# DLRM tower, batch 512: last two looked-up tables multiplied in sample halves, transposes of early gathers placed later, b2 added by one float32r matmul

## The chip, the cores and the metric

The kernel runs on one core of one Trainium2 chip. The metric is the device time of one execution in microseconds, as the median of several runs. Times inside an execution come from one profiled execution.

## The reference, cut to what matters

```python
e = jnp.stack([tbl_0[ids[:, 0]], ..., tbl_25[ids[:, 25]]], axis=1)      # 512 samples, 26 tables, 128 wide
combined = jnp.concatenate([dense[:, None, :], e], axis=1)              # 27 features of 128 for each sample
z = jnp.einsum('bfd,bgd->bfg', combined, combined)                      # 27 x 27 products for each sample
h = jnp.concatenate([dense, z[:, iu, ju], dense], axis=1)               # pairs f < g: 351, and dense twice
h = jnp.maximum(h @ W_top1 + b_top1, 0.0)                               # 607 -> 512
h = jnp.maximum(h @ W_top2 + b_top2, 0.0)                               # 512 -> 256
y = h @ W_top3                                                          # 256 -> 1
```

All data are float32.

## The kernel before, in words

The samples are worked on in four tiles of 128. Everything ends up in `et`, which holds the 27 features of each sample with the 128 embedding elements on the partitions. There are two ways into it.

**Twelve tables by one-hot products.** Twelve tables of at most 1024 rows are loaded whole (`raw`, five slots). Each is cut into 8 chunks of 128 rows. DVE writes, for every chunk, a 128 x 512 matrix of ones and zeros that says which sample wants which row (`onehots`, L560). To keep float32 exactness the table is split into a float32r part and a rest: ACT writes `tab_hi` (`split`, L500), DVE writes `tab_lo` (L547), each for half a table, so 24 splits for 12 tables. PE multiplies both parts by the one-hot matrix (L403 and L405), 96 chunks with two matmuls of 512 columns each, in the PSUM banks 6 and 7 in turn. A finished table is copied to `et` (`copy_onehot`, L506 on ACT, L590 on DVE). DVE may be `OH_SLOTS` one-hot matrices ahead of PE, and 6 split halves may be alive.

**Fourteen tables by gathers.** POOL issues 56 indirect DMAs (L371), one for each table and tile, in 16 groups of 3 or 4 (groups 0 to 3 belong to tile 0, 4 to 7 to tile 1, and so on). PE transposes the group (`group`, L415), ACT or DVE copies it to `et` (L515, L594). Ten groups can wait in `gathered`.

**Then, for each tile t**: `gram` multiplies the features of each sample with themselves (L435 for tile 0, two samples at once, 128 matmul records; L439 for the others, 256 records). `evac` (L525, L604) and `select` (L614) bring the pairs into `g_sb`, in four parts s; a `select` of a part waits for its `evac`. `mlp1` (L456) makes the 512 hidden values in four blocks c, `relu` (L534) takes them out, `bias2` (L465) puts b2 into the bank of the second layer as a product of the identity with `b2_bc`, `mlp2` (L473) adds the second layer, and DVE closes with relu, the product with W_top3 and the sum (L619). `gram` of tile t needs `select` of tile t - 2; `mlp1` of tile t needs all four `select` of tile t.

**Order.** Each engine runs through a list written out by hand (`PE_ORDER`, `ACT_ORDER`, `DVE_ORDER`); an engine never passes an instruction that waits. SP issues the loads in program order. Load number i of the ids (from i = 4 on) waits until the one-hot matrices of table i - 4 are written, and what stands behind it waits too:

```python
            load_ids(NOH - 1)
            for k in range(max(NOH - 7, 0), KT):
                load_w1(k)
            sp.dma_start(w1_sb[:, KT, :], w1d[:, 0, :]).then_inc(wd_in, 16)
            load_piece(NOH)
            sp.dma_start(w2_sb[:, :, :], w2).then_inc(w2_in, 16)
            sp.dma_start(b1_sb[:, :], b1_t).then_inc(small_in, 16)
            sp.dma_start(w3_bc[:, :], w3[0, :].partition_broadcast(P)).then_inc(small_in, 16)
            sp.dma_start(b2_bc[:, :], b2[0, :].partition_broadcast(P)).then_inc(small_in, 16)
```

So b2, the last load, is issued behind the ids of the last table, which wait for 64 one-hot matrices.

## Time and profile before

| | us |
|---|---|
| median of 3 runs | 119.74 (118.23 to 121.43) |
| profiled execution, its own time | 116.58 |
| its span, first to last instruction | 114.8 |
| last one-hot matrix written by DVE | 63.8 |
| first gram matmul | 66.7 |
| last matmul ends | 112.4 |

The profiled execution is 1.8 us longer than its span and 3.2 us shorter than the median of the runs. PE is busy in 87% of the span, DVE in 71%, ACT in 54%, POOL in 60%. The mean granted clock of TensorE is 0.984.

### The profile page before, as it was taken

To read this page: it belongs to the slowest core of one execution; us is meant where nothing else is said; L and a number is where in the kernel's file an instruction comes from. 1 tells how busy PE (TensorE), PEld (TensorE's weight loads), DVE (VectorE), ACT (ScalarE), POOL (GpSimd) and SP (SyncE) were. 2 spreads that over 40 slices of the span, in tenths; PEclk is the share of its full clock that TensorE was granted. 3 is DMA by queue.
4 is the path that set the end of the run, shared out by engine and by line. 5 is a ranking of instruction groups with operands and counts; after the bars stand their busy time and mean duration, and the time that the engine had idled before them with its cause. 6 is when DMAs were issued, how large, how long until landed. Compare 5 with 4: busy or idle time off the path is not lost.

```text
span 114.8 us, 3369 instructions
## 1 busy us (share of the span) xinstructions
...
## 2 busy tenths in 40 slices
...
DMA packets 7135, 16.00 MB, mean 139 GB/s; under 512 B 1872, under 2 KB 2128, under 8 KB 7120
## 3 DMA queue, kind: packets, MB, share of 16 engines
...
q14 instruction: 4, 0.03, 0.1%
HBM read 15.78 MB, written 0.00 MB: 138 GB/s over the span
## 4 chain that ended last, share of the span: by engine, by line
PE 41%; POOL 31%; issue 10%; DMA 7%; ACT 5%; DVE 3%; DVEq 0%
POOL gathered L371 31%; PE acc L456 15%; DMA gathered<-in_tbl,ids_i 5%; PE acc L439 5%; ACT g_sb L525 5%; PE acc L405 5%; PE acc L403 5%; PE acc L473 5%; PE acc L435 4%; PE acc L415 3%; DVE g_sb L614 2%; DMA ids_i<-in_ids 2%; DVE et L590 1%; PE acc L465 1%; DVE acc L619 0%
## 5 line engine op out<-in xcount | busy, mean ns | idle before, releaser
L371 POOL DMA_INDIRECT gathered<-in_tbl,ids_i x56 | 68.1, 1215 | 18.1 <-issue 16.8
L560 DVE TENSOR_SCALAR onehot<-ids_bc,rowid 128x512 fp32r<-128x512 int32 x96 | 40.3, 485 | 5.2 <-PE acc L405 3.4
L403 PE MATMUL acc<-onehot,tab_hi 128*128 128x512 f32 x96 | 39.4, 411 | 3.0 <-DVE tab_lo L547 2.6
L405 PE MATMUL acc<-onehot,tab_lo 128*128 128x512 f32 x96 | 38.3, 399 | 0.0
L403 PEld LDWEIGHTS acc<-onehot,tab_hi 128*128 128x128 f32 x96 | 18.6, 194 | 7.4 <-DVE tab_lo L547 2.9
L405 PEld LDWEIGHTS acc<-onehot,tab_lo 128*128 128x128 f32 x96 | 18.6, 194 | 3.6
L515 ACT ACTIVATE et<-acc 128x512 f32<-128x512 f32 (+1 forms) x13 | 13.4, 1028 | 10.5 <-PE acc L415 10.4
L525 ACT ACTIVATE g_sb<-acc 27x128 f32<-27x128 f32 x48 | 12.9, 268 | 9.4 <-PE acc L435 4.4
L506 ACT ACTIVATE et<-acc 128x512 f32<-128x512 f32 x11 | 12.6, 1142 | 9.7 <-PE acc L405 9.7
L500 ACT ACTIVATE tab_hi<-raw 128x512 fp32r<-128x512 f32 x24 | 14.7, 641 | 5.5 <-DMA raw<-in_oh_tables 3.7
L456 PE MATMUL acc<-g_sb,w_sb 128*128 128x128 f32 x128 | 16.9, 275 | 0.0
L547 DVE TENSOR_TENSOR tab_lo<-raw,tab_hi 128x512 fp32r<-128x512 f32 x24 | 15.6, 683 | 1.0 <-ACT tab_hi L500 0.9
L614 DVE COPY_PREDICATED g_sb<-in_ring,acc 27x128 f32<-27x128 int32 x48 | 14.2, 296 | 2.6 <-ACT g_sb L525 1.6
L456 PEld LDWEIGHTS acc<-g_sb,w_sb 128*128 128x128 f32 x128 | 15.6, 192 | 0.0
L415 PE MATMUL acc<-ident,gathered 128*128 128x128 f32 x56 | 9.2, 283 | 5.3 <-DMA gathered<-in_tbl,ids_i 5.3
L534 ACT ACTIVATE h1t_sb<-acc,b_sb 128x128 f32<-128x128 f32 x16 | 5.7, 365 | 13.0 <-PE acc L456 12.9
L415 PEld LDWEIGHTS acc<-ident,gathered 128*128 128x128 f32 x56 | 6.7, 143 | 7.6 <-issue 6.5
L439 PE MATMUL acc<-et 128*32 128x27 f32 x768 | 9.8, 195 | 0.9 <-issue 0.7
L439 PEld LDWEIGHTS acc<-et 128*32 128x32 f32 x768 | 8.3, 110 | 3.0 <-issue 2.0
L619 DVE SCALAR_TENSOR_TENSOR acc<-acc,w_bc 128x256 f32<-128x256 f32 x4 | 1.7, 432 | 12.1 <-PE acc L473 12.1
L604 DVE COPY g_sb<-acc 27x128 f32<-27x128 f32 x16 | 4.6, 286 | 4.7 <-PE acc L439 3.8
L473 PE MATMUL acc<-w_sb,h1t_sb 128*128 128x256 f32 x32 | 7.7, 382 | 0.0
...
## 6 DMA issues: line engine op xcount, KB each, us to landing
...
gathered<-in_tbl,ids_i POOLq DMA_INDIRECT x56, 4.2
...
```

The costliest lines, as they stand in the source:

```text
L371: pool.indirect_dma_start(out=gathered[:, g % GATHER_SLOTS, a * DIM:(a + 1) * DIM], out_offset=None, in_=tables[s], in_offset=bass.Indirec ...
L403: nc.tensor.matmul(oh_bank(i), tab_hi[:, h % TAB_SLOTS, cc * DIM:(cc + 1) * DIM], rows, start=(c == 0), stop=False)
L405: last = nc.tensor.matmul(oh_bank(i), tab_lo[:, h % TAB_SLOTS, cc * DIM:(cc + 1) * DIM], rows, start=False, stop=(c == CHUNKS - 1))
L415: last = nc.tensor.transpose(bank(4)[:, a * P:(a + 1) * P], gathered[:, g % GATHER_SLOTS, a * DIM:(a + 1) * DIM], ident[:, :])
L439: last = nc.tensor.matmul(gram_dst(n, s, j), e, e[:, 0:F], start=True, stop=True)
L456: last = nc.tensor.matmul(h1_bank(c), w1_sb[:, k, c * P:(c + 1) * P], x, start=(n == 0), stop=(n == KT))
L473: last = nc.tensor.matmul(h2_ps, h1t_sb[:, t % 2, c, :], w2_sb[:, c, :], start=False, stop=(c == BLOCKS - 1))
L500: nc.scalar.activation(tab_hi[:, h % TAB_SLOTS, :], raw[:, raw_slot(i), half * HALF:(half + 1) * HALF], ACT.Copy)\
L525: last = nc.scalar.activation(g_block(n, s, q), gram_block(n, s, SPAN + KT * q), ACT.Copy)
L547: nc.vector.tensor_tensor(tab_lo[:, h % TAB_SLOTS, :], raw[:, raw_slot(i), half * HALF:(half + 1) * HALF], f32(tab_hi[:, h % TAB_SLOTS, :] ...
L560: nc.vector.tensor_scalar(onehot[:, x % OH_SLOTS, :], ids_bc[:, i % IDS_SLOTS, :], rowid[:, c:c + 1], None, ALU.is_equal).then_inc(onehot_ ...
L614: last = nc.vector.copy_predicated(g_block(n, s, q), mask, gram_block(n, s, KT * q))
```

## The change

- **Halves.** The one-hot products of tables 10 and 11 (chunks 80 to 95) are made for samples 0 to 255 first and then for samples 256 to 511 (`half_chunk`), with matmuls of 256 columns, in banks 6, 7 and then 2, 3. So 64 matmuls of 256 columns stand for 32 of 512. `gram` of tiles 0 and 1 needs only the first halves. Four pieces of `gram` 0 stand behind the fourth second-half chunk, the fifth behind the sixth, the rest behind the last.
- **One-hot slots** are 16 instead of 8.
- **Groups later.** The transposes of groups 0 to 7 stood behind chunks 8, 19, 26, 33, 44, 55, 63, 71; they stand behind 18, 30, 37, 45, 56, 68, 81, 86 (the last two among the first halves). Group 8 moves from behind chunk 83 to behind the fourth piece of `gram` 0; group 9 still comes behind all chunks. Groups 10 and 11, which stood inside `gram` 0 and 1, stand behind `gram` 1 and behind the second block of `mlp1` 0.
- **`gram` 0** works on one sample at a time, like the others (256 records), in two banks instead of four.
- **b2.** ACT makes the float32r part of b2 (`b2_hi`), DVE the rest in partitions 64 to 127 (`b2_lo`), and one float32r matmul of 256 columns ahead of each `mlp2` adds both; `bias2` is gone.
- **Who does what.** `gram` 0 is evacuated by ACT alone (before: three parts by ACT, one by DVE), `gram` 1 by DVE in three parts and ACT in one. Both copies of table 10 and 11 are made by DVE. The lists are rewritten; DVE begins with six one-hot matrices ahead of its first `split` and not eight. In the diff the fragments stand in the order PE, ACT, DVE, and the new functions behind them in the same order.

```diff
-OH_SLOTS = 8
+OH_SLOTS = 16
+
+HALVED = 2
...
-WIDE = (0,)
-GRAM_BANKS = [(0, 4), (6, 8), (0, 2), (6, 8)]
+WIDE = ()
+GRAM_BANKS = [(0, 2), (6, 8), (0, 2), (6, 8)]
...
-EVAC_BY = ["AAAV", "AAAA", "VAVA", "VAAA"]
-
-GROUP_BY = "AAAAAAAAAAVAVAAV"
-ONEHOT_BY = "AAAAAAAAAAAV"
+EVAC_BY = ["AAAA", "VVVA", "VVAA", "VAAA"]
+
+GROUP_BY = "AAAAAAAAAVAVAVVA"
+ONEHOT_BY = "AAAAAAAAAAVVVV"
 
 PE_ORDER = [
...
+    ("oh", 75), ("oh", 76), ("oh", 77), ("oh", 78), ("oh", 79), ("half", 80, 0), ("half", 81, 0), ("group", 6),
+    ("half", 82, 0), ("half", 83, 0), ("half", 84, 0), ("half", 85, 0), ("half", 86, 0), ("group", 7),
+    ("half", 87, 0), ("half", 88, 0), ("half", 89, 0), ("half", 90, 0), ("half", 91, 0), ("half", 92, 0),
+    ("half", 93, 0), ("half", 94, 0), ("half", 95, 0), ("half", 80, 1), ("half", 81, 1), ("half", 82, 1),
+    ("half", 83, 1), ("gram", 0, 0), ("gram", 0, 1), ("gram", 0, 2), ("gram", 0, 3), ("group", 8), ("half", 84, 1),
+    ("half", 85, 1), ("gram", 0, 4), ("half", 86, 1), ("half", 87, 1), ("half", 88, 1), ("half", 89, 1),
+    ("half", 90, 1), ("half", 91, 1), ("half", 92, 1), ("half", 93, 1), ("half", 94, 1), ("half", 95, 1),
+    ("group", 9), ("gram", 0, 5), ("gram", 0, 6), ("gram", 0, 7), ("gram", 1, 0), ("gram", 1, 1), ("gram", 1, 2),
+    ("gram", 1, 3), ("gram", 1, 4), ("gram", 1, 5), ("gram", 1, 6), ("gram", 1, 7), ("group", 10), ("mlp1", 0, 0),
+    ("mlp1", 0, 1), ("group", 11), ("mlp1", 0, 2), ("mlp1", 0, 3), ("gram", 2, 0), ("gram", 2, 1), ("gram", 2, 2),
+    ("mlp2", 0), ("group", 12), ("mlp1", 1, 0), ("gram", 2, 3), ("gram", 2, 4), ("group", 13), ("gram", 2, 5),
+    ("gram", 2, 6), ("gram", 2, 7), ("group", 14), ("mlp1", 1, 1), ("mlp1", 1, 2), ("group", 15), ("mlp1", 1, 3),
+    ("gram", 3, 0), ("gram", 3, 1), ("mlp2", 1), ("gram", 3, 2), ("gram", 3, 3), ("gram", 3, 4), ("gram", 3, 5),
+    ("gram", 3, 6), ("gram", 3, 7), ("mlp1", 2, 0), ("mlp1", 2, 1), ("mlp1", 2, 2), ("mlp1", 2, 3), ("mlp1", 3, 0),
+    ("mlp2", 2), ("mlp1", 3, 1), ("mlp1", 3, 2), ("mlp1", 3, 3), ("mlp2", 3),
...
 ACT_ORDER = [
...
+    ("group", 4), ("split", 19), ("split", 20), ("copy", 7), ("split", 21), ("split", 22), ("group", 5), ("b2_hi",),
+    ("split", 23), ("copy", 8), ("copy", 9), ("group", 6), ("group", 7), ("group", 8), ("evac", 0, 0),
+    ("evac", 0, 1), ("evac", 0, 2), ("evac", 0, 3), ("evac", 1, 3), ("group", 10), ("relu", 0, 0), ("relu", 0, 1),
...
 DVE_ORDER = [
...
+    ("split", 18), ("oh", 57), ("oh", 58), ("oh", 59), ("oh", 60), ("oh", 61), ("oh", 62), ("oh", 63), ("oh", 64),
+    ("split", 19), ("oh", 65), ("oh", 66), ("oh", 67), ("oh", 68), ("split", 20), ("split", 21), ("oh", 69),
+    ("split", 22), ("oh", 70), ("oh", 71), ("oh", 72), ("oh", 73), ("oh", 74), ("oh", 75), ("oh", 76), ("oh", 77),
+    ("split", 23), ("oh", 78), ("oh", 79), ("oh", 80), ("oh", 81), ("oh", 82), ("oh", 83), ("oh", 84), ("oh", 85),
...
+    ("oh", 95), ("copy", 10), ("copy", 11), ("b2_lo",), ("dense_sum",), ("copy", 12), ("copy", 13), ("group", 9),
+    ("select", 0, 0), ("select", 0, 1), ("select", 0, 2), ("select", 0, 3), ("evac", 1, 0), ("evac", 1, 1),
...
+            def half_chunk(x, half):
+                i, c = divmod(x, CHUNKS)
+                if c == 0 and half == 0:
+                    for e, count in copied_by(ONEHOT_BY, i - 1):
+                        pe.wait_ge(oh_copied[e], count)
+                cols = slice(half * OH_COLS // 2, (half + 1) * OH_COLS // 2)
+                rows = onehot[:, x % OH_SLOTS, cols]
+                h = SPLITS.index((i, 2 * c // CHUNKS))
+                pe.wait_ge(tab_lo_ready, h + 1)
+                pe.wait_ge(onehot_ready, x + 1)
+                cc = c % (CHUNKS // 2)
+                nc.tensor.matmul(half_bank(i, half), tab_hi[:, h % TAB_SLOTS, cc * DIM:(cc + 1) * DIM], rows,
+                                 start=(c == 0), stop=False)
+                last = nc.tensor.matmul(half_bank(i, half), tab_lo[:, h % TAB_SLOTS, cc * DIM:(cc + 1) * DIM], rows,
+                                        start=False, stop=(c == CHUNKS - 1))
+                if c == CHUNKS - 1:
+                    last.then_inc(half_done, 1)
...
-            def bias2(t):
-                if t == 0:
-                    pe.wait_ge(small_in, 48)
-                else:
-                    pe.wait_ge(y_ready, t)
-                nc.tensor.matmul(h2_bank()[:, 0:H2], ident[:, :], b2_bc[:, :], start=True, stop=False)
-
             def mlp2(t):
                 if t == 0:
                     pe.wait_ge(w2_in, 16)
+                    pe.wait_ge(b2_rows_ready, 3)
+                    pe.wait_ge(b2_lo_ready, 1)
+                else:
+                    pe.wait_ge(y_ready, t)
+                nc.tensor.matmul(h2_bank(), b2_rows[:, :], b2_split[:, :], start=True, stop=False)
...
+            def b2_hi():
+                act.wait_ge(small_in, 48)
+                nc.scalar.activation(b2_split[:, :], b2_bc[:, :], ACT.Copy).then_inc(b2_hi_ready, 1)
...
+            def b2_rows_set():
+                nc.vector.memset(f32(b2_rows[:, :]), 0.0).then_inc(b2_rows_ready, 1)
+                dve.wait_ge(b2_rows_ready, 1)
+                nc.vector.memset(f32(b2_rows[0:1, :]), 1.0).then_inc(b2_rows_ready, 1)
+                nc.vector.memset(f32(b2_rows[P // 2:P // 2 + 1, :]), 1.0).then_inc(b2_rows_ready, 1)
+            def b2_lo():
+                dve.wait_ge(b2_hi_ready, 1)
+                nc.vector.tensor_tensor(b2_split[P // 2:P, :], b2_bc[P // 2:P, :], f32(b2_split[P // 2:P, :]),
+                                        ALU.subtract).then_inc(b2_lo_ready, 1)
```

`half_bank(i, half)` is 256 columns of bank 6 + i % 2 or 2 + i % 2. The sum of L619 now writes its products to `y_terms` in SBUF and no longer into the bank of the second layer.

## Rows read from the trace of the kernel before

**Rows 1.** Who waited for whom: engine, line, releaser, us in total, times, longest

```profile
PE acc L415 <- DMA gathered<-in_tbl,ids_i: 5.3, 3, 4.2
DVE onehot L560 <- PE acc L405: 3.4, 3, 3.0
```

**Rows 2.** Busy time by stage, 28 to 37 us: engines, granted clock, DMA share, GB/s

```profile
28.00:37.00 9.00, 4.81 (x17) 3.70 (x16) 5.08 (x12) 1.87 (x3) 7.17 (x7) 0.81 0.75 264
```

**Rows 3.** Timeline of PE, one-hot matmuls in the slow and the fast stretch

```profile
33.94 0.63 PE L403 MATMUL acc<-onehot,tab_hi 128*128 128x512 f32 x1
34.37 0.63 PE L405 MATMUL acc<-onehot,tab_lo 128*128 128x512 f32 x1
...
43.15 0.39 PE L403 MATMUL acc<-onehot,tab_hi 128*128 128x512 f32 x1
43.38 0.39 PE L405 MATMUL acc<-onehot,tab_lo 128*128 128x512 f32 x1
```

**Rows 4.** Timeline of DVE: start, busy, instructions merged

```profile
5.62 3.25 DVE L560 TENSOR_SCALAR onehot<-ids_bc,rowid 128x512 fp32r<-128x512 int32 x8 [1.76 <-DMA ids_bc<-in_ids_t]
...
29.88 1.27 DVE L560 TENSOR_SCALAR onehot<-ids_bc,rowid 128x512 fp32r<-128x512 int32 x3
...
47.86 1.89 DVE L547 TENSOR_TENSOR tab_lo<-raw,tab_hi 128x512 fp32r<-128x512 f32 x3
49.66 3.25 DVE L560 TENSOR_SCALAR onehot<-ids_bc,rowid 128x512 fp32r<-128x512 int32 x8
52.83 1.29 DVE L547 TENSOR_TENSOR tab_lo<-raw,tab_hi 128x512 fp32r<-128x512 f32 x2
...
62.58 1.27 DVE L560 TENSOR_SCALAR onehot<-ids_bc,rowid 128x512 fp32r<-128x512 int32 x3
```

**Rows 5.** Timeline of SP's queue around the last loads

```profile
45.95 0.33 SPq L305 DMA_DIRECT2D ids_bc<-in_ids_t  x1
...
48.90 0.64 SPq L347 DMA_DIRECT2D b_bc<-in_b  x1
```

**Rows 6.** DMA issues: KB, us from issue to landing

```profile
b_bc<-in_b SPq DMA_DIRECT2D x1, 128.0 KB, 6.9
```

**Rows 7.** Groups by line: count, busy us, mean ns, idle before

```profile
L500 ACT ACTIVATE tab_hi<-raw 128x512 fp32r<-128x512 f32 x24 | 14.7, 641 | 5.5 <-DMA raw<-in_oh_tables 3.7 <-PE acc L405 1.8
L534 ACT ACTIVATE h1t_sb<-acc,b_sb 128x128 f32<-128x128 f32 x16 | 5.7, 365 | 13.0 <-PE acc L456 12.9
```

**Rows 8.** Timeline of PE behind the one-hot products

```profile
66.69 2.54 PE L435 MATMUL acc<-et 128*64 128x54 f32 x80 [0.45 <-DVE et L590]
71.18 1.60 PE L439 MATMUL acc<-et 128*32 128x27 f32 x96
76.72 0.46 PE L456 MATMUL acc<-dense,w_sb 128*128 128x128 f32 x2 [0.69 <-DVE g_sb L614]
98.76 1.67 PE L439 MATMUL acc<-et 128*32 128x27 f32 x160
```

**Rows 9.** Timeline of ACT and DVE behind gram 0: evac and select

```profile
71.30 3.36 ACT L525 ACTIVATE g_sb<-acc 27x128 f32<-27x128 f32 x12 [4.42 <-PE acc L435]
74.69 1.89 DVE L614 COPY_PREDICATED g_sb<-in_ring,acc 27x128 f32<-27x128 int32 x6 [0.23 <-ACT g_sb L525]
```

**Rows 10.** Timeline of POOL: a gather among one-hot matrices and the last

```profile
52.55 2.48 POOL L371 DMA_INDIRECT gathered<-in_tbl,ids_i  x1 [0.30 <-issue]
86.80 0.94 POOL L371 DMA_INDIRECT gathered<-in_tbl,ids_i  x1 [0.30 <-issue]
```

**Rows 11.** Busy time by stage, 89.6 to 90 us (columns as in Rows 2)

```profile
89.60:90.00 0.40, 0.40 (x6) 0.40 (x5) 0.39 (x2) 0.39 (x2) 0.00 (x0) 1.00 0.09 20
```

**Rows 12.** The chain that ended last: start, us, what

```profile
89.61 3.35 PE acc L456 x30
...
110.25 0.43 PE acc L465 x2
...
112.45 0.43 DVE acc L619
```

More of the change, by code:

```diff
@@ L26 @@
 CHUNKS = OH_ROWS // P
-OH_SLOTS = 8
+OH_SLOTS = 16
+HALVED = 2
+COPIES = [(i, None) for i in range(NOH - HALVED)] + [(i, h) for h in range(2 if HALVED else 0)
+                                                     for i in range(NOH - HALVED, NOH)]
+COPIES_DONE = [len(COPIES) - (HALVED if t < TILES // 2 else 0) for t in range(TILES)]
 IDS_SLOTS = 4
@@ L127 @@
 ]
 DVE_ORDER = [
-    ("ring",), ("oh", 0), ("oh", 1), ("oh", 2), ("oh", 3), ("oh", 4), ("oh", 5), ("oh", 6), ("oh", 7), ("split", 0),
-    ("split", 1), ("split", 2), ("split", 3), ("oh", 8), ("oh", 9), ("oh", 10), ("split", 4), ("split", 5),
[12 rows of a table removed]
-    ("dense_sum",), ("copy", 11), ("group", 10), ("evac", 0, 3), ("select", 0, 0), ("select", 0, 1),
-    ("select", 0, 2), ("select", 0, 3), ("select", 1, 0), ("select", 1, 1), ("group", 12), ("select", 1, 2),
-    ("select", 1, 3), ("mlp2", 0), ("evac", 2, 0), ("select", 2, 0), ("select", 2, 1), ("evac", 2, 2),
@@ L147 @@
-    ("select", 2, 2), ("group", 15), ("select", 2, 3), ("mlp2", 1), ("evac", 3, 0), ("select", 3, 0),
-    ("select", 3, 1), ("select", 3, 2), ("select", 3, 3), ("mlp2", 2), ("mlp2", 3),
[14 rows of a table added]
+    ("oh", 95), ("copy", 10), ("copy", 11), ("b2_lo",), ("dense_sum",), ("copy", 12), ("copy", 13), ("group", 9),
+    ("select", 0, 0), ("select", 0, 1), ("select", 0, 2), ("select", 0, 3), ("evac", 1, 0), ("evac", 1, 1),
+    ("evac", 1, 2), ("group", 11), ("select", 1, 0), ("select", 1, 1), ("select", 1, 2), ("select", 1, 3),
@@ L149 @@
+    ("mlp2", 0), ("group", 13), ("evac", 2, 0), ("group", 14), ("select", 2, 0), ("evac", 2, 1), ("select", 2, 1),
+    ("select", 2, 2), ("select", 2, 3), ("mlp2", 1), ("evac", 3, 0), ("select", 3, 0), ("select", 3, 1),
+    ("select", 3, 2), ("select", 3, 3), ("mlp2", 2), ("mlp2", 3),
 ]
@@ L227, in bank, with half_cols, half_bank @@
             return acc[:, b * 512:(b + 1) * 512]
+        def half_cols(half):
+            return slice(0, OH_COLS) if half is None else slice(half * OH_COLS // 2, (half + 1) * OH_COLS // 2)
+        def half_bank(i, half):
+            return oh_bank(i) if half is None else bank((6, 2)[half] + i % 2)[:, 0:OH_COLS // 2]
         def oh_bank(i):
@@ L285, in h2_bank @@
         def h2_bank():
-            return bank(5)
+            return bank(5)[:, 0:H2]
         PIECES = list(range(NOH))
@@ L446, in mlp1 @@
                     pe.wait_ge(w_sum_ready, 1)
-                    for e, count in copied_by(ONEHOT_BY, NOH):
+                    for e, count in copied_by(ONEHOT_BY, len(COPIES)):
                         pe.wait_ge(oh_copied[e], count)
@@ L475, in mlp2 @@
                 last.then_inc(h2_ready, 1)
-            steps = {"warm": warm, "oh": chunk, "group": group, "gram": gram, "mlp1": mlp1, "bias2": bias2,
+            steps = {"warm": warm, "oh": chunk, "half": half_chunk, "group": group, "gram": gram, "mlp1": mlp1,
                      "mlp2": mlp2}
@@ L623, in _ @@
             steps = {"split": split, "oh": onehots, "copy": copy_onehot, "dense_sum": dense_sum,
-                     "group": group, "evac": evac, "select": select, "ring": ring, "mlp2": mlp2}
+                     "group": group, "evac": evac, "select": select, "ring": ring, "mlp2": mlp2,
+                     "b2_rows": b2_rows_set, "b2_lo": b2_lo}
             for kind, *at in DVE_ORDER:
```

67 lines of the change are left out of this document (35 added, 32 removed), and 41 rows, old and new, of tables (DVE_ORDER, PE_ORDER).

## The prediction

> **What bounds the kernel now.** I read the list of waits first. PE stands still 5.3 us for gathers, 4.2 of it at once, and DVE in turn 3.4 us for PE [rows 1]. The timeline of DVE shows what lies behind that: it writes one-hot matrices and splits almost without pause from 5.62 us [rows 4]. Eight matrices take 52.83 - 49.66 = 3.17 us, 0.396 each; three splits take 49.66 - 47.86 = 1.80 us, 0.60 each [rows 4]. A chunk (one matrix, a quarter of a split) thus costs DVE 0.396 + 0.15 = 0.546 us, and PE two matmuls of 0.23 (43.38 - 43.15) [rows 3], 0.46, and with its share of the groups 0.50. So DVE is the slower of the two by a little, and PE's waits for gathers cost DVE time only because it can run 8 chunks ahead and no more. Behind the one-hot products PE is hardly idle (0.45 ahead of gram 0, 0.69 ahead of the first mlp1 [rows 8]), and the end is a chain of PE work: mlp1, the b2 product, mlp2, then DVE [rows 12]. Two chains must be watched besides: evac and select of gram 0, which hold mlp1 0, and the gathers, the last of which is issued at 86.80 us [rows 10].
>
> **Groups later, 16 slots: when does DVE finish?** Check of the rates: 42 matrices and 14 splits give 42 x 0.396 + 14 x 0.60 = 25.0 us; the trace needs 29.88 + 1.27 - 5.62 = 25.5 [rows 4], so I multiply by 1.02. All 96 and 24 are 52.4 x 1.02 = 53.5 us. If DVE never waits, it ends at 5.62 + 53.5 = 59.1 us instead of 62.58 + 1.27 = 63.85 [rows 4]. The three fills of b2_rows lie ahead of the first ids, where DVE waits 1.76 us [rows 4]; I cost them at nothing, and at most some 0.6 us if the ids came early. Of the groups at their new places, DVE's pace brings PE to chunk 45 at 5.62 + (46 x 0.396 + 15 x 0.60) x 1.02 = 33.4 us, and the gather of group 3 had landed somewhat ahead of 33.94, where PE is at the second chunk behind it [rows 3]. The later groups move as far or nearly so, and a wait of one or two us is taken up by the 16 slots.
>
> **b2_hi on ACT.** This is the new wait. ACT runs b2_hi ahead of split 23, and it waits for the last load of all. SP issues that load 48.90 - 45.95 = 2.95 us behind the ids of the last table [rows 5], and these wait for 64 matrices. At DVE's pace these are there at 5.62 + (64 x 0.396 + 19 x 0.60) x 1.02 = 43.1 us. With 2.95 and the 6.9 us to landing [rows 6] b2 is there at 52.95. Behind it ACT needs b2_hi (128x256, between 0.365 for 128x128 and 0.641 for 128x512 [rows 7]; 0.45, as it lies nearer the smaller) and split 23 (0.64): 54.1 us with the signals. DVE wants to do split 23 at 5.62 + (78 x 0.396 + 23 x 0.60) x 1.02 = 51.2 us. So it stands still 2.9 us, and with 0.6 + 18 x 0.396, times 1.02, 7.9 us, it ends at **62.0** and not 59.1. Queued behind b2_hi on ACT are also the copies of tables 8 and 9, for which chunk 80 and 88 wait. Bounds: nothing, if the load landed 2.9 us sooner than its row says; 2.9, if it takes 6.9. I take the row of the very same load, since the same loads stand ahead of it.
>
> PE has nothing to do for some 3 us before 54 us. In the trace such a stop (4.2 us [rows 1]) is followed by a granted clock of 0.81 in the stage [rows 2], matmuls starting 0.43 us apart (34.37 - 33.94 [rows 3]), the lower of the two levels. In the changed kernel PE then waits for DVE anyway (0.40 us for each chunk, against 0.23 of first-half work, 0.43 at the lower clock), so I cost this at nothing; without that cover it is some 1.2 us.
>
> **Halves.** 64 matmuls of 256 columns take the place of 32 of 512. No row shows one. Bounds: mlp1 matmuls of 128 columns with a fresh weight load each follow at 3.35 / 30 = 0.112 us [rows 12]; a 512-column one takes 0.23 [rows 3]. I take 0.114, half of the longer and nearest to the shorter row: 16 second-half chunks are 16 x 0.228 = 3.65 us. The first halves hide behind DVE, unless one matmul costs over 0.20. By the Trainium skill (page "TensorE: Matmul & The Clock Gate", section "LDWEIGHTS (loading the stationary operand)") the load of 128 columns takes columns / 1.2 ns, an estimated 107 ns, whatever streams behind it, so halving the columns takes away the cover that made it free: by that the step is still 0.11, and the sum the same. The 0.112 us in rows 12 agrees.
>
> **Gram 0 narrow.** Before: 66.69 to 71.18, with group 10 in it [rows 8]. Narrow: 96 records took 1.60 us in gram 1, 160 took 1.67 in gram 3 [rows 8], so 256 are 2.7 to 4.3 us; 3.3, between them, since the gram of tile 0 runs warm but among evacuations.
>
> **Sum up to mlp1 0.** Chunk 95 of the first halves is multiplied at 62.3; then second halves 3.65, gram 0 3.3, groups 8 and 9 1.0: gram 0 is complete at 70.25, and was at 71.2. The copies of the first halves by DVE are ready when the fourth second-half chunk is done (62.3 + 0.9), so PE waits for them little. Then evac by ACT alone: 12 pieces took 3.36 us [rows 9], 16 are 4.5; the last select is half of 1.89 [rows 9], 0.95; with signals 5.6. The trace had 76.72 - 71.3 = 5.4. Meanwhile PE does gram 1 (3.0) and group 10 (0.4), ending at about 73.7, and stands idle 2.2 us. **mlp1 0 starts at 75.9, 0.8 us earlier** than at 76.72 [rows 8]. The overlap bought 1.9 us at DVE and loses 1.1 of it to work put behind it.
>
> **From there to the end** PE had 110.25 + 0.43 + 1.74 = 112.4, minus 76.7: 35.7 us [rows 8, 12]. Less the b2 products: each takes 0.43 [rows 12] and becomes one matmul of 256 columns, 0.11: 4 x 0.32 = 1.3. Plus group 11, which now comes behind this point: 0.4. Less an idle quarter us: 34.6. I followed the list in order: DVE finishes select 1 some 0.1 us ahead of where PE wants it, mlp1 3 again waits for the last select of gram 3. b2_lo (half the partitions, about 0.4 us) and dense_sum lie ahead of DVE's copies of the second halves, which wait for PE for longer. PE ends at 75.9 + 34.6 = 110.5, 1.9 us earlier. Forecast for this execution: 116.58 - 1.9 = 114.7 us, or **117.8** against the median of 119.74. Less than 2% is about what a measurement of this kernel can't tell from no change.
>
> **Rivals.**
> 1. *b2 doesn't hold split 23* (it lands by some 50 us, or the stall is taken up). DVE ends at 59.1, mlp1 0 starts at 73.0. Then the gathers hold the end: the last is issued at 86.80 [rows 10], and the DMA engines are still busy up to 90 [rows 11], landed at about 89.5; POOL has no less to do than before. Ahead of group 15 PE has seven blocks of mlp1 (30 matmuls in 3.35 us [rows 12], so 1.12 each, 7.8), gram 2 (3.2), mlp2 0 (1.85), groups 11 to 14 (1.9), so it wants it 14.8 us after mlp1 0, at 87.8, waits 1.7, and ends 34.6 - 14.8 = 19.8 us after 89.5, at 109.3: **-3.1 us, 116.6**. For it: the load could meet a shorter queue. Against: its row. The Trainium skill (page "SBUF — State Buffer", section "Who interferes with whom") says that a DVE operation in a two-port mode and a GpSimd one exclude each other. Gathers beside one-hot matrices reach 2.48 us, and 0.94 when these are over [rows 10], which agrees; by this rule a DVE without pauses pushes the gathers back in the first 59 us and gives it back after, so the floor stays.
> 2. *The clock isn't hidden.* PE does 0.23 of work in every 0.40 us up to 62 us; if it is still at the lower level when the second halves begin, 12 half matmuls cost 0.1 more each: 1.2 us, **-0.7, 119.0**. For it rows 2 and 3, against it that a PE at the lower level has 0.43 of work in 0.40, without idle.
> 3. *The halves don't come at half the price*, and the kernel is slower. Only the 32 second-half matmuls count, and the first halves above 0.20. The change is lost when 32 (x - 0.114) exceeds 1.9, at x = 0.17. At 0.23, the price of a whole one, it is 32 x 0.116 + 32 x 0.03 = 4.7 us more: **+2.8, 122.5**. For it: no row shows a float32r matmul of fewer than 512 columns; against: 0.112 at 128 columns.
>
> **Chances.** Forecast 0.45 (its own range 117.0 to 118.8: gram rates 2.7 to 4.3, landing), rival 1 0.25, rival 2 0.15, rival 3 0.10, something else 0.05. The forecast's lower edge and most of rival 1 are more than 2.4 us faster: 0.10 + 0.22 + 0.05, and with the spread of the runs 0.38. Slower by over 2%: part of rival 3 and of the rest, 0.10. Range: down to rival 1 with its narrower gram rates (116.6 - 1.0), up to rival 2 and the first part of rival 3: 115.6 to 119.9.
>
> **What the new profile would show.** ACT: b2_hi waits for a DMA until about 53 us, split 23 right behind it. DVE: an idle stretch of some 3 us ahead of split 23, its last matrix at 62. No wait of PE for a gather over 1 us. Half matmuls 0.11 to 0.12 apart. PE idle some 2 us ahead of mlp1 0, which starts near 76. The b2 products at 0.11. Wrong would make it: b2 landing early, a gather late at its new place by more than the slots hold, groups 8 or 9 waiting among the grams, or an idle PE whose clock stays low into the grams.

## The result and the profile after

The changed kernel takes **123.75 us** (median of 4 runs, 123.54 to 124.12) against 118.98 us for the kernel before on the same chip: ratio 1.050, 95% interval [1.043, 1.057]. It is 5% slower, where 117.8 us was forecast. The profiled execution took 123.69 us, its span is 121.9. Some executions of one and the same kernel, above all of the kernel before, run in a slower state, some per cent longer; the ratios are formed from the fast ones alone, the medians from all, so the two needn't agree.

Up to the end of DVE's one-hot matrices the trace goes as worked out. The timeline of DVE around b2's wait, which answers to [rows 4]:

```profile
45.36 1.28 DVE L598 TENSOR_TENSOR tab_lo<-raw,tab_hi 128x512 fp32r<-128x512 f32 x2
...
47.62 3.24 DVE L611 TENSOR_SCALAR onehot<-ids_bc,rowid 128x512 fp32r<-128x512 int32 x8
53.27 0.69 DVE L598 TENSOR_TENSOR tab_lo<-raw,tab_hi 128x512 fp32r<-128x512 f32 x1 [2.41 <-ACT tab_hi L543]
53.88 7.21 DVE L611 TENSOR_SCALAR onehot<-ids_bc,rowid 128x512 fp32r<-128x512 int32 x18
```

DVE waits 2.41 us for split 23 and ends at 53.88 + 7.21 = 61.1. The list of waits names the cause on ACT, and shows what is new, 4.6 + 2.2 us in which PE stood still and "issue" is all that released it (columns as in [rows 1]):

```profile
ACT b_split L577 <- DMA b_bc<-in_b: 4.2, 1, 4.2
...
PE acc L483 <- issue: 4.6, 5, 1.9
...
PE acc L500 <- issue: 2.2, 1, 2.2
```

The timeline of PE behind the one-hot products answers to [rows 8]. L483 is gram, L500 mlp1; xN is the number of matmul records in an unbroken run:

```profile
62.66 1.82 PE L483 MATMUL acc<-et 128*32 128x27 f32 x128
...
69.67 1.56 PE L483 MATMUL acc<-et 128*32 128x27 f32 x96
71.40 1.83 PE L483 MATMUL acc<-et 128*32 128x27 f32 x127 [0.16 <-issue]
75.10 1.90 PE L483 MATMUL acc<-et 128*32 128x27 f32 x128 [1.87 <-issue]
78.83 0.20 PE L483 MATMUL acc<-et 128*32 128x27 f32 x1 [1.83 <-issue]
79.66 0.63 PE L500 MATMUL acc<-dense,w_sb 128*128 128x128 f32 x2
...
100.46 0.77 PE L483 MATMUL acc<-et 128*32 128x27 f32 x66
101.43 1.26 PE L483 MATMUL acc<-et 128*32 128x27 f32 x126 [0.20 <-issue]
102.63 0.49 PE L500 MATMUL acc<-dense,w_sb 128*128 128x128 f32 x2
105.28 1.16 PE L500 MATMUL acc<-g_sb,w_sb 128*128 128x128 f32 x8 [2.16 <-issue]
...
117.68 1.89 PE L516 MATMUL acc<-w_sb,h1t_sb 128*128 128x256 f32 x8
```

mlp1 0 starts at 79.66 and not at 75.9; PE ends at 117.68 + 1.89 = 119.6 and not at 110.5. See the lengths of the stretches that end in a long stop: 127, 128, and 126 + 2 records, wherever the stop falls, in gram or in the midst of an mlp1 block. The stages, first of the kernel before, then of the one after (columns as in [rows 2]; the clock is the number ahead of the DMA share):

```profile
70.00:80.00 10.00, 8.44 (x360) 7.50 (x356) 7.41 (x24) 7.34 (x25) 7.56 (x9) 1.00 0.23 55
...
102.00:113.00 11.00, 10.07 (x68) 8.69 (x66) 4.23 (x15) 3.86 (x13) 0.00 (x0) 1.00 0.01 1
```

```profile
70.00:80.00 10.00, 5.94 (x341) 5.04 (x329) 5.33 (x17) 5.19 (x20) 7.55 (x8) 0.78 0.23 56
...
102.00:113.00 11.00, 8.84 (x136) 8.56 (x125) 4.67 (x16) 5.06 (x17) 0.00 (x0) 0.84 0.01 3
```

Behind the stops the granted clock sinks to its lower level (1.2 GHz) for a while: in the chain, the 20 matmuls of the first two mlp1 blocks take 3.53 us, the next 20 take 2.23:

```profile
79.86 3.53 PE acc L500 x20
...
83.72 2.23 PE acc L500 x20
```

**What the stops are.** A record is a weight load and a matmul, two instructions of PE. The page counts PE and PEld, 1374 each before and 1530 each after. One queue of part 3 carries instructions; the two pages, before and after:

```profile
PE 100.1 (87%) x1374; PEld 85.1 (74%) x1374; DVE 81.2 (71%) x206; ACT 61.7 (54%) x116; POOL 69.1 (60%) x64
...
q8 instruction: 11, 0.18, 0.7%
```

```profile
PE 105.0 (86%) x1530; PEld 89.5 (73%) x1530; DVE 85.5 (70%) x222; ACT 59.1 (48%) x107; POOL 68.8 (56%) x64
...
q8 instruction: 12, 0.20, 0.7%
```

2748 / 256 = 10.7 and 3060 / 256 = 12.0: the packets fit blocks of 256 instructions, 128 records. The DMA view of short windows finds a packet of this queue in each of 72.50 to 72.75 and 76.00 to 76.25 us:

```profile
q8 instruction: 1, 0.02, 28.7%
...
q8 instruction: 1, 0.02, 33.2%
```

PE goes on 2.6 and 2.8 us after the first of these times, at 75.10 and 78.83. From one restart to the next it is 3.73 us (in the runs below 3.45 to 4.00, where a whole block of gram lies between). So **where one block of gram follows another, PE gets a block of 128 records about each 3.7 us**, and gram works through one in 1.9 us (15 ns a record). That much could be read from the trace. The experiments had to tell whether it is the cause.

### The profile page after: what moved, and what is told of

Read it like the earlier page. It is cut to its first block, busy times and chain, and to the rows that moved or that the text cites. A ratio compares the mean times of both kernels' runs of the same rounds, so it can differ in the third digit from the quotient of the medians.

```text
span 121.9 us, 3706 instructions
## 1 busy us (share of the span) xinstructions
PE 105.0 (86%) x1530; PEld 89.5 (73%) x1530; DVE 85.5 (70%) x222; ACT 59.1 (48%) x107; POOL 68.8 (56%) x64
## 4 chain that ended last, share of the span: by engine, by line
PE 50%; DVE 28%; DMA 9%; issue 9%; SPq 2%; ACT 1%; DVEq 0%
DVE onehot L611 19%; PE acc L500 17%; PE acc L483 11%; DVE tab_lo L598 9%; PE acc L516 6%; DMA b_bc<-in_b 5%; PE acc L459 4%; PE acc L446 4%; DMA ids_bc<-in_ids_t 4%; PE acc L448 3%; PE acc L428 2%; PE acc L430 2%; PE acc L512 1%; ACT tab_hi L543 1%; SPq L371 0%
## 5 line engine op out<-in xcount | busy, mean ns | idle before, releaser
L428 PE MATMUL acc<-onehot,tab_hi 128*128 128x512 f32 x80 | 32.8, 410 | 5.5 <-DVE onehot L611 4.4
L430 PE MATMUL acc<-onehot,tab_lo 128*128 128x512 f32 x80 | 31.6, 395 | 0.0
L428 PEld LDWEIGHTS acc<-onehot,tab_hi 128*128 128x128 f32 x80 | 15.0, 188 | 13.4 <-DVE tab_lo L598 8.0
L500 PE MATMUL acc<-g_sb,w_sb 128*128 128x128 f32 x128 | 19.3, 301 | 2.2 <-issue 2.2
L500 PEld LDWEIGHTS acc<-g_sb,w_sb 128*128 128x128 f32 x128 | 18.1, 218 | 2.4 <-issue 2.4
L572 ACT ACTIVATE g_sb<-acc 27x128 f32<-27x128 f32 x40 | 10.7, 269 | 15.3 <-PE acc L483 14.8
L483 PE MATMUL acc<-et 128*32 128x27 f32 x1024 | 13.8, 198 | 5.0 <-issue 4.6
L430 PEld LDWEIGHTS acc<-onehot,tab_lo 128*128 128x128 f32 x80 | 15.1, 189 | 2.1
L483 PEld LDWEIGHTS acc<-et 128*32 128x32 f32 x1024 | 11.5, 112 | 5.9 <-issue 4.9
L446 PE MATMUL acc<-onehot,tab_hi 128*128 128x256 f32 x32 | 9.1, 317 | 0.0
L448 PE MATMUL acc<-onehot,tab_lo 128*128 128x256 f32 x32 | 8.6, 301 | 0.0
```

The costliest lines, as they stand in the source:

```text
L428: nc.tensor.matmul(oh_bank(i), tab_hi[:, h % TAB_SLOTS, cc * DIM:(cc + 1) * DIM], rows, start=(c == 0), stop=False)
L430: last = nc.tensor.matmul(oh_bank(i), tab_lo[:, h % TAB_SLOTS, cc * DIM:(cc + 1) * DIM], rows, start=False, stop=(c == CHUNKS - 1))
L446: nc.tensor.matmul(half_bank(i, half), tab_hi[:, h % TAB_SLOTS, cc * DIM:(cc + 1) * DIM], rows, start=(c == 0), stop=False)
L448: last = nc.tensor.matmul(half_bank(i, half), tab_lo[:, h % TAB_SLOTS, cc * DIM:(cc + 1) * DIM], rows, start=False, stop=(c == CHUNKS - 1))
L483: last = nc.tensor.matmul(gram_dst(n, s, j), e, e[:, 0:F], start=True, stop=True)
L500: last = nc.tensor.matmul(h1_bank(c), w1_sb[:, k, c * P:(c + 1) * P], x, start=(n == 0), stop=(n == KT))
```

## The experiments

Where no ratio is given, the median stands beside that of the kernel before on the same chip (118.88 for the first four, 118.72 for the next four, 122.63 for e9 to e12, 120.5 for e13 to e16, 119.5 for the last two). The kernel before alone scattered from 115.7 to 124.5 us, so small differences of medians are not read. All edits are to the changed kernel unless said. The timelines compare better by one span, from the end of DVE's last one-hot matrix to the end of PE's last matmul: 48.6 us in the kernel before (63.85 to 112.41), 58.5 in the changed one.

### First set: which part costs?

**e1_b2late**: b2 is rounded later, so that split 23 doesn't wait.

```diff
 ACT_ORDER: - ("b2_hi",), ("split", 23), ("copy", 8), ("copy", 9)
            + ("split", 23), ("copy", 8), ("copy", 9), ("b2_hi",)
```

> The changed kernel, but ACT does b2_hi behind the copy of table 9 and no longer ahead of split 23. The theory I now hold: PE runs out of instructions. Every stop of PE that the trace puts down to issue ends 2.4 to 2.8 us after a 16 KB packet of the instruction queue starts (72.5 to 75.10, 76.0 to 78.83, 102.5 to 105.28), so 256 small instructions need some 3.7 us whatever they do, and gram 0 in its narrow form brings 256 more. By it, taking the 2.4 us stop of DVE away brings the one-hot matrices to an end at about 58.6 us and the kernel gains 1 to 2.5 us: it stays slower than the kernel before by over 2% (119.5 to 121.5 beside 116.6 to 119). The rival: the stop ahead of split 23, with the lower clock behind it and the work put behind it, is most of the loss. By it the time comes down by 4 us or more, to or below the kernel before.

Measured: 122.79 us, ratio 1.050 [1.031, 1.068], no gain. The profiled execution was the longest of the five (127.38). In it DVE ended at 58.8, but one gather took 8.22 us on POOL, and PE waited 6.0 us for it; that explains this execution, not the ratio. The timeline of POOL:

```profile
50.73 8.22 POOL L396 DMA_INDIRECT gathered<-in_tbl,ids_i  x1 [0.30 <-issue]
59.26 0.94 POOL L396 DMA_INDIRECT gathered<-in_tbl,ids_i  x1 [0.31 <-issue]
```

It ended 0.1 us after DVE's 18 unbroken matrices (51.6 to 58.8). The same shows in e5, e6, e7, e11, e14 and e17: one gather of 4.05 to 6.04 us each, and each ended 0.1 us after the last matrix. The stops stayed: 2.13 and 1.75 us in gram 1, 1.61 in mlp1 2.

**e2_whole**: no halves, gram 0 wide again; b2 by float32r and the later transposes stay.

```diff
-HALVED = 2 ; WIDE = ()   ; GRAM_BANKS = [(0, 2), ...
+HALVED = 0 ; WIDE = (0,) ; GRAM_BANKS = [(0, 4), ...
```

> The changed kernel, but tables 10 and 11 are multiplied whole, and gram 0 is wide again (128 records, four banks); groups, 16 slots, b2 by float32r and the orders stay. Theory of the instruction supply: 256 instructions fewer stand ahead of mlp1 0 and 64 fewer for the halves, so the stops of 1.87 and 1.83 us in gram 1 shrink to one of a microsecond or less, and the kernel gains 4 to 6 us, to 118 to 120, about as fast as the kernel before or a little faster, though DVE still stops 2.4 us for b2. Rival (the halves lose by the work put behind DVE's end, or the b2 wait is the loss): under 2 us gained.

Measured: 117.17 us, 0.993 [0.982, 1.005]. DVE ends at 62.0 (in the changed kernel 61.1), PE 52.5 us later; two stops, 1.15 and 0.44 us, clock 1.00 behind. So the loss is in the halves or in the narrow gram 0, or in both.

**e3_fill**: eight float32 matmuls of 256 columns (16 records, unused), one behind each piece of gram 1.

```diff
 ("gram", 1, 0), + ("fill",), ("gram", 1, 1), + ("fill",), ...
+def fill(): pe.wait_ge(small_in, 48)
+    nc.tensor.matmul(h2_bank(), ident[:, :], b2_bc[:, :], start=True, stop=True)
```

> The changed kernel with eight float32 products of 256 columns (identity with b2) added, one behind each piece of gram 1: 16 matmul records of 0.22 us, 3.5 us more work for PE, and 32 more instructions, in a bank that nobody reads. Their result is not used. Theory of the instruction supply: PE would stand still in gram 1 for 3.7 us anyway, the added work lies in these stops and the clock stays up, so the time stays within 1 us of the changed kernel, or falls a little. Rival (PE is bound by its work, or waits for something that the added work only postpones): 3 to 3.5 us slower.

Measured: 120.61 us, 1.027 [1.013, 1.041]. Added work in gram 1, 3.5 us of it, makes the kernel no slower. Gram 1 has no stop left, mlp1 0 starts at 80.01 (79.66 without the fills), and 79.5 to 83.5 us runs at clock 1.00 (0.63). A stop of 2.68 us stays in gram 3.

**e4_narrow**: the kernel before, with gram 0 narrow and nothing else.

```diff
-WIDE = (0,) ; GRAM_BANKS = [(0, 4), (6, 8), (0, 2), (6, 8)]
+WIDE = ()   ; GRAM_BANKS = [(0, 2), (6, 8), (0, 2), (6, 8)]
```

> The kernel before, but gram 0 works on one sample at a time (256 records instead of 128, in two banks). Theory of the instruction supply: 256 more instructions between 66 and 77 us cost one more 16 KB block, 2 to 4 us, and a stop put down to issue appears or grows in gram 0 or 1. Rival (narrow records cost their own time alone, as I reckoned in the prediction: 3.3 us for 4.15): 0.5 to 1 us faster.

Measured: 123.37 us, 1.044 [1.023, 1.065]. The narrow gram 0 costs the old kernel much of what the change costs. One more block of 128 records lies among the grams, and there are three stops in place of one:

```profile
75.38 1.64 PE L439 MATMUL acc<-et 128*32 128x27 f32 x128 [0.60 <-issue]
78.83 1.04 PE L439 MATMUL acc<-et 128*32 128x27 f32 x62 [1.81 <-issue]
...
82.89 1.53 PE L439 MATMUL acc<-et 128*32 128x27 f32 x97 [1.19 <-issue]
```

But 8.4 us of waits for gathers lie in this execution too, and DVE ends at 68.9. From there to PE's end it takes 51.4 us, 2.8 more than in the kernel before. The 97 records behind the last stop are as many as in that kernel: 128 more records add a block and leave the ends of the others where they were.

### Second set: repairs, one by one

**e5_wide** keeps the halves; the second halves stand side by side in bank 5, so that gram 0 can be wide. **e6_wide_gram3** also spreads gram 3 among the blocks of mlp1 2. **e7_all** is e6 with e1's b2. **e8_breath** is e1 with nine short reads of PSUM by DVE among its last matrices.

```diff
e5: -WIDE = ()   + WIDE = (0,) ; second halves: + bank(5)[:, i % 2 * 256:...]
e6: +("gram", 3, 2), ("gram", 3, 3), ("mlp1", 2, 0), ("gram", 3, 4), ("gram", 3, 5), ("mlp1", 2, 1), ...
e8: +nc.vector.tensor_copy(scrap[:, n, :], bank(0)[:, 0:P])      # behind every third matrix
```

> The changed kernel with the halves kept, but gram 0 wide again (128 records in place of 256, banks 0 to 3); to make room the second halves of tables 10 and 11 lie side by side in bank 5 and their copies wait for both. Theory of the instruction supply: one 16 KB block fewer ahead of mlp1 0, so one of the two stops of 1.9 us in gram 1 goes and mlp1 0 starts 3 to 4 us earlier: 118.5 to 121, 2.5 to 5 us below the changed kernel. Rival (the halves themselves, with work put behind DVE's end, make the loss): less than 1 us gained, or a loss, since a wide gram 0 is 0.8 us longer by its own time.

> As e5_wide, and the pieces of gram 3 stand between the blocks of mlp1 2 (2 pieces, block 0, 2 pieces, block 1, 2 pieces, blocks 2 and 3), with relu 2,0 and 2,1 ahead of the evac of gram 3 on ACT. Theory of the instruction supply: the stop of 2.16 us behind gram 3 and the stretch at the lower clock behind it go, 2 to 4 us less than e5_wide; gram 3 itself ends some 2 us later, so 1 to 3 us remain: 116.5 to 119. Rival: the stop moves and the time stays within 1 us of e5_wide.

> As e6_wide_gram3, and b2_hi behind the copy of table 9. With the instructions no longer the bound, DVE's 2.4 us ahead of split 23 should show: 1 to 2 us less, 115 to 117.5, below the kernel before. But in the profiled run of e1_b2late one gather took 8.22 us on POOL, from 50.73 to 58.95, over all of DVE's last 18 one-hot matrices (51.61 to 58.82), and PE then waited 6.0 us for it: where that happens here, nothing is gained or 2 to 4 us are lost, and the runs scatter.

> As e1_b2late, with nine short DVE copies from PSUM (128x128, about 0.2 us each, into a scrap tile that nobody reads) behind every third of the last one-hot matrices, from 70 on. It tests what held the gather of 8.22 us. If DVE's unbroken run of one-hot matrices keeps POOL out, no gather from 50 us on is longer than 2.5 us, PE waits under 1 us for groups 6 and 7, and in spite of 1.8 us more DVE work the slow runs (127.4, 124.0) don't come back: 120 to 122. Rival (DMA traffic holds it): a gather of 5 us or more comes again, and the time rises by the added work.

| | us | ratio | seen in the trace |
|---|---|---|---|
| e5 | 121.26 | 1.025 [1.010, 1.040] | stops 0.92, 1.44, 1.89; waits for gathers 4.3 |
| e6 | 121.91 | 1.030 [1.011, 1.050] | no stop in gram 3, but mlp1 3 waits 2.6 for select |
| e7 | 125.87 | 1.063 [1.045, 1.080] | one wait of 4.8 for a gather |
| e8 | 122.69 | 1.030 [1.006, 1.053] | no long gather; stops 1.73, 1.80, 2.16 |

e5 to e7 missed: a stop stayed or moved, or a wait took its place. In e5 the stops of gram 1 fall where the changed kernel has them (128 records, then 1), in e2 with 89 records left: of the two edits that e2 takes back, it is the halves that shifted the ends of the blocks. e8 did one thing, on the gathers. From 53.6 to 60 us each takes 1.08 us; with all stops there, the time hardly falls.

```profile
53.62 1.08 POOL L399 DMA_INDIRECT gathered<-in_tbl,ids_i  x1 [0.31 <-issue]
55.01 1.08 POOL L399 DMA_INDIRECT gathered<-in_tbl,ids_i  x1 [0.30 <-issue]
```

### Third set: a count of instructions, or a place?

**e9_whole_breath** is e2 with four short reads, **e10_whole_b2late_breath** the same with late b2 and six, **e12_halves_breath** is e5 with four. **e11_pad** is the changed kernel with 48 tiny float32 matmuls (96 records, 192 instructions, unused), one behind each of chunks 10 to 57.

```diff
e11: +def pad(): nc.tensor.matmul(bank(0)[0:32, 0:27], ident[:, 0:32], ident[:, 0:27], start=True, stop=True)
```

> As e2_whole (tables whole, gram 0 wide), with four short DVE copies from PSUM into a scrap tile that nobody reads, behind one-hot matrices 81, 85, 89 and 93: 0.8 us more DVE work. In four profiled runs one gather stood on POOL until DVE's last 18 one-hot matrices were over (8.22, 6.04, 4.45 and 6.03 us). If these short reads let POOL in, no gather behind 54 us is longer than 1.5 us; e2_whole had none of the long ones in its profile, so its median should stay within 1 us (117 to 118) and its upper runs come down. Rival: nothing changes but 0.8 us more.

> As e9_whole_breath, and b2_hi behind the copy of table 9 (six of the short reads, from matrix 72 on). DVE no longer waits 2.7 us ahead of split 23 and POOL is let in, so the one-hot stage ends 1.5 to 2 us earlier than in e9; with gathers arriving in time and one block of instructions fewer, 1 to 2 us less than e9: 115 to 116.5, below the kernel before. Rival (PE then waits for groups 6 to 9 or for instructions instead): within 0.5 us of e9.

> The changed kernel with 48 tiny float32 products (96 matmul records of 128x27, 192 instructions) added, one behind each of the chunks 10 to 57, where PE waits for DVE; nobody reads them. Theory of the instruction supply: the limits of the 16 KB blocks (256 instructions) move by 192, to where they lie for e2_whole, whose stop in gram 3 was 0.44 us and not 2.16. So the stop of 2.16 us behind gram 3 and the lower clock behind it shrink or go, while those in gram 0 and 1 stay or move by up to 1 us: 1 to 3 us faster than the changed kernel (120.5 to 122.5), in spite of work added. Rival (the stops belong to the place in the program, not to the count of instructions): the same stops, the same time or up to 1.5 us more.

> As e5_wide (halves kept, gram 0 wide, second halves in bank 5), with the four short DVE reads of e9. Beside e9 it tells what the halves alone do, with the gathers let in for both. If the 3.7 us between e5_wide and e2_whole came from gathers kept out (6.04 us in the profiled run of e5_wide), it lies within 1.5 us of e9 (118 to 119.5). If it came from the halves, by 3.65 us of second halves behind DVE's end and by where the instruction blocks fall, it stays 2.5 us or more above e9.

Measured: e9 119.09, e10 117.56, e12 124.17, e11 127.79 us, before 122.63 (but 115.69 in its fastest execution there, beside 116.42, 114.47, 121.89 and 127.00, so its median there is no measure for theirs). e9 and e12 each had a wait for a gather (3.5 and 5.5 us), e10 too (5.6); in e9 and e12 it was over by 50.5 and 52.4 us, ahead of the first short read, which stands behind split 23. e11 is slow because a pad between two chunks costs 0.37 us, and DVE ends at 72.8. Behind that it bears the count out: PE ends 50.0 us after DVE, against 58.5 in the changed kernel. Its stops have moved:

```profile
85.84 1.15 PE L487 MATMUL acc<-et 128*32 128x27 f32 x97 [1.43 <-issue]
...
106.81 1.04 PE L487 MATMUL acc<-et 128*32 128x27 f32 x98
108.34 0.99 PE L487 MATMUL acc<-et 128*32 128x27 f32 x94 [0.49 <-issue]
```

97 is 1 + 96, and 98 is 66 - 96 + 128.

### Fourth set: the shift alone

**e13_lump48**: the 48 tiny matmuls in one lump behind chunk 77, where PE idles for b2. **e14_lump16**: 16 of them. **e15_lump48_breath** was meant as e12 with the 48; the kernel that ran has gram 0 narrow and the second halves in banks 2 and 3, so it is e13 with e12's four short reads, and not what its expectation describes. **e16_whole_b2late_breath2**: e10 again.

```diff
 ("oh", 77), + 48 x ("pad",)
```

> The changed kernel with 48 tiny matmuls (192 instructions of TensorE, results unused) in one lump behind chunk 77, where TensorE idles about 2.4 us for b2's stall. Theory (256-instruction blocks): where the blocks end moves as in the run with 48 tiny matmuls spread over chunks 10 to 57, but at a cost of at most 1 us, since TensorE idles there. The stop in gram 3 falls from 2.16 us to about 0.5, one stop of 1.4 us is left in gram 1 in place of 1.87 and 1.83, the clock is 1.00 behind DVE's end, and from DVE's end to TensorE's end it takes 50 to 52 us (58.5 in the changed kernel): 114 to 118 us, against 123.75. Rival (stops belong to places in the code, not to a count of instructions): stops and time as in the changed kernel, 123 to 125 us. Second rival: the tiny matmuls themselves bring a block's stop into the one-hot chunks on the path; then the time is in between, 119 to 122.

> The same with 16 tiny matmuls, 64 instructions, a quarter of a block. Theory: each block's end moves by 64 instructions, some 32 matmul records, earlier in the program; the stops of gram 1 and gram 3 stay, but come some 0.5 us of matmul time earlier, at 74.6 and 104.8 instead of 75.1 and 105.3, and the sum of the stops changes by under 1.5 us: 121 to 124 us. Rival (a place in the code): stops in the same groups at the same records. Rival (any added work fills the queue): as much faster as with 48.

> 48 tiny matmuls behind chunk 77, as in the first, the halves' second parts side by side in bank 5 with gram 0 wide, and four short reads of PSUM among DVE's last eighteen one-hot matrices. Theory: gram 0 wide takes one block (256 instructions) away ahead of gram 1, and the tiny ones bring 192 back, so the blocks' ends fall nearly where the changed kernel has them less 64 instructions; the stops in gram 1 sum to 1 to 3 us. If the halves cost nothing but their instructions, this is at 115 to 119 us; if they cost by themselves (more waits, more copies), it stays at 120 or above, as the run with halves, breath and no tiny matmuls did.

> The version without halves, with float32r for b2, its first half rounded late and six short reads of PSUM, once more beside the kernel before, since the kernel before scattered from 115.7 to 123.5 us. Theory (float32r and the later transposes are no loss, a gather that lands late costs by itself): 115 to 119 us and a ratio of 0.97 to 1.0. Rival (the six short reads cost their 0.15 us each and nothing is won): ratio 1.0 to 1.02.

Measured: e13 **118.36**, e14 125.11, e15 117.67 us, e16 118.28 with ratio 0.985 [0.972, 0.999]; before 120.5. PE's timeline in e13, then in e14:

```profile
52.77 3.22 PE L510 MATMUL acc<-ident 128*32 128x27 f32 x96
...
68.92 3.82 PE L488 MATMUL acc<-et 128*32 128x27 f32 x255
74.50 1.56 PE L488 MATMUL acc<-et 128*32 128x27 f32 x97 [1.76 <-issue]
...
76.68 0.64 PE L505 MATMUL acc<-dense,w_sb 128*128 128x128 f32 x2
...
96.52 1.04 PE L488 MATMUL acc<-et 128*32 128x27 f32 x98
97.81 0.99 PE L488 MATMUL acc<-et 128*32 128x27 f32 x94 [0.25 <-issue]
```

```profile
75.93 2.10 PE L485 MATMUL acc<-et 128*32 128x27 f32 x128 [1.63 <-issue]
79.66 0.65 PE L485 MATMUL acc<-et 128*32 128x27 f32 x33 [1.63 <-issue]
...
102.31 1.57 PE L485 MATMUL acc<-et 128*32 128x27 f32 x162
106.04 0.64 PE L485 MATMUL acc<-et 128*32 128x27 f32 x30 [2.16 <-issue]
```

In e13 DVE ends its matrices at 61.2, as in the changed kernel, and PE at 112.3, so 51.2 us behind it and not 58.5. The same pads in a smaller number (e14) give 60.4, in an execution of 125.52 us; the fastest of e14 took 120.84, that of e13 115.65. My time for e14 (121 to 124) was 1 us short. The row of 255 records also bounds the rule of 3.7 us: two blocks' worth of gram ran in 3.82 us without a stop, behind half matmuls of 0.12 us, so a block can lie ready when the records ahead of it are long.

48 pads also kept PE busy in its gap, and the clock up (1.00 in 54.5 to 61 us, 0.74 in the changed kernel). Is that the gain? The same stretch in e2, which loses nothing, and in e14, which keeps its stops (columns as in [rows 2]):

```profile
54.50:61.00 6.50, 5.59 (x19) 4.45 (x20) 6.50 (x17) 2.59 (x3) 5.21 (x5) 0.74 0.16 42
```

```profile
54.50:61.00 6.50, 6.50 (x65) 5.48 (x64) 6.47 (x17) 1.88 (x2) 5.89 (x3) 0.98 0.08 22
```

A low clock there goes with no loss, a high one with all the stops, so it isn't the clock of that stretch. The next kernels move the count without any pad.

**e17_nowarm**: no pads; the 30 warm-up transposes at the start are left out, 60 instructions fewer. **e18_warm1_b2late_breath**: one warm-up in place of 30, late b2, six short reads.

```diff
-    ("warm", 30), ("oh", 0), ...
+    ("warm", 0), ("oh", 0), ...
```

> The changed kernel without its 30 warm-up transposes at the start (the results of these are unused): 60 instructions fewer ahead of everything else. Theory (only the count of instructions modulo 256 matters): 60 fewer puts the blocks' ends where 192 more put them, within 4 instructions, and no matmul is added. The stop in gram 3 is 0 to 0.6 us (2.16 in the changed kernel), the stops in gram 1 sum to some 1.8 us (3.7), and from DVE's last one-hot matrix to TensorE's end it takes 50 to 52 us (58.5); the first chunks run at the lower clock, which DVE's pace hides or not: 115 to 120 us. Rival (the 48 tiny matmuls helped because they kept TensorE busy in its gap and so the clock up at 54.5 to 61 us): then taking the warm-up away brings nothing back, stops and time stay as in the changed kernel, 122 to 125 us.

> The changed kernel with one warm-up transpose in place of 30, b2's first half rounded behind copy 9 (so that DVE doesn't wait for it in front of split 23) and six short reads of PSUM among DVE's last one-hot matrices (so that gathers pass). Theory: blocks' ends as in the kernel without warm-up, no wait for b2, DVE's one-hot matrices end near 60 us, then 50 to 52 us to TensorE's end: 113 to 118 us where no gather is late. Rival (the gathers' own pace sets TensorE's start of gram 0): DVE's earlier end is given back in a wait for a gather, 117 to 120 us.

Measured: e17 **117.20 us, 0.985 [0.976, 0.993]**; e18 **116.44 us, 0.980 [0.971, 0.988]**. With 60 instructions fewer at the start, 5% slower becomes 1.5% faster (in separate measurements, each beside the kernel before). The timeline of PE in e17:

```profile
70.58 3.81 PE L483 MATMUL acc<-et 128*32 128x27 f32 x253
75.70 1.54 PE L483 MATMUL acc<-et 128*32 128x27 f32 x99 [1.31 <-issue]
...
77.86 0.74 PE L500 MATMUL acc<-dense,w_sb 128*128 128x128 f32 x2
...
98.21 1.82 PE L483 MATMUL acc<-et 128*32 128x27 f32 x192
...
111.67 1.89 PE L516 MATMUL acc<-w_sb,h1t_sb 128*128 128x256 f32 x8
```

DVE ends at 62.8, PE at 113.6: 50.7 us. (Its clock is 1.00 in 54.5 to 61 us too, so it doesn't part the clock from the count; e2 and e14 do.) DVE's end is 1.75 us later than in the changed kernel. That is the price of starting cold: the first chunks run at the lower clock, ACT's copy of table 0 and the split behind it come late, and DVE waits:

```profile
17.26 0.69 DVE L598 TENSOR_TENSOR tab_lo<-raw,tab_hi 128x512 fp32r<-128x512 f32 x1 [1.89 <-ACT tab_hi L543]
```

e17 gains in spite of it. All kernels with the order of the changed one fit one count. Of R records added ahead of the grams, (1 + R) modulo 128 is left behind the last block's end in gram 1, and the end in gram 3 stands at (66 - R) modulo 128:

| | R | gram 1: count gives, trace | gram 3: count gives, trace | DVE's end to PE's end |
|---|---|---|---|---|
| changed | 0 | 1, 1 | 66, 66 | 58.5 |
| e14 | +32 | 33, 33 | 34 + 128, 162 | 60.4 |
| e11 | +96 | 97, 97 | 98, 98 | 50.0 |
| e13 | +96 | 97, 97 | 98, 98 | 51.2 |
| e15 | +96 | 97, 97 | 98, no stop | 52.9 |
| e17 | -30 | 99, 99 | 96, no stop | 50.7 |
| e18 | -29 | 100, 100 | 95, 95 | 51.1 |

Where 95 to 98 records of gram 3 stand ahead of an end, the next block holds some 30 matmuls of mlp1 (3.35 us [rows 12]) and covers its own fetch; where 66 do, it holds 126 short ones and 2 of mlp1, and the stop falls on the path. At 162 the block ahead of the end is all gram 3. The kernel before had a good count: 97 records behind the end in gram 1, with one stop of 0.72 us, and no long one in gram 3.

## Why the prediction was wrong

**DVE's end, b2's stall: right.** Predicted b2's arrival 52.95, stall 2.9, end 62.0; measured 52.3, 2.4, 61.1. No wait of PE for a gather over 1 us, right in this execution; that was luck, as the waits of 3.3 to 6.0 us in the profiled executions of e1, e7, e9, e10, e12, e14 and e15 show.

**Clock not hidden (rival 2): no.** The clock was 0.74 in 54.5 to 61 us but was back before the second halves.

**Halves' price (rival 3): no.** Half matmuls start 0.12 us apart (0.114 predicted). The kernel came out near that rival's 122.5 us for another reason. The b2 product takes 0.12 us behind mlp1, as predicted (0.11), but 0.32 behind gram.

**Gram 0 narrow, 3.3 us, and gram 1, 3.0 us: the step that failed.** I counted matmuls by time per record (2.7 to 4.3 us for 256) and put the supply of instructions at nothing. The narrow form adds 128 records, one block; the halves, with 32 more, moved the blocks' ends (by 40 records' worth, from 89 left in e2 to 1 in e5). Gram 0 was complete at 71.2 and not at 70.25, with a stop of 0.57 us in it. Gram 1, reckoned at 3.0 us, took from 71.40 to 79.0, 7.6 us, with stops of 1.87 and 1.83. And the path changed: I had PE idle for 2.2 us until the last select of gram 0. That select came at 75.81 + 0.94 = 76.75, but PE, still in gram 1, reached mlp1 0 only at 79.66, +3.8 to the forecast of 75.9:

```profile
75.81 0.94 DVE L669 COPY_PREDICATED g_sb<-in_ring,acc 27x128 f32<-27x128 int32 x3 [0.23 <-ACT g_sb L572]
```

**"From there to the end 34.6": failed too**, 119.6 - 79.7 = 39.9. In it are the stop of 2.16 in mlp1 2, small ones of 0.46, and matmuls at the lower clock behind the stops (1.3 us in the first 20 of mlp1 0, some 1.6 in the second and third block of mlp1 2). With the count moved, e13 needs 112.3 - 76.7 = 35.6 and e17 35.7, so that of the 5.3 us missed some 4.2 come back. Of the 10.0 us between DVE's end and PE's end by which I was short (58.5 against 48.5), moving the count alone gives back 7.3 to 7.8; the rest is mostly the stop of 1.3 to 1.8 left in gram 1.

The clue was in the trace of the kernel before: a stop of 0.72 us with nothing but "issue" for its reason, in front of 97 records, and 11 packets on the instruction queue. I read PE as hardly idle there and costed it at nothing.

```profile
74.76 1.27 PE L439 MATMUL acc<-et 128*32 128x27 f32 x97 [0.72 <-issue]
```

**The gathers (rival 1).** Its floor was not reached in the changed kernel. Removing b2's hold (e1, e7) brought not 116.6 but, in the profiled executions, a held gather. In the seven kernels with short reads of PSUM no gather behind 50 us took over 1.5 us. The Trainium skill (page "SBUF — State Buffer", section "Who interferes with whom") has two-port DVE operations and GpSimd exclude each other. The 8.22 us agree, and 1.08 with PSUM reads in between; four gathers of 1.28 us beside the same 18 matrices in the changed kernel show that the hold doesn't always come. The prediction used that rule for a slowdown spread evenly, when a single gather can be kept out over the whole run of matrices.

**What stays open.** By how much the halves and the narrow gram 0 each share in the loss isn't parted further than e4 and e5 do it. The kernel before was not run without its warm-up, so how much of e17's 1.5% and e18's 2.0% is owed to that alone isn't shown. Nor is what makes a gather pass in one execution and wait in another, or why a block takes 3.7 us. e18 has the lowest median of all kernels here, but not beside all of them on one chip; what late b2 and what the short reads do in it was not parted.
